# Moving the MLP's statistics, root, normalisations and quantisations within the last steps of a step-driven kernel

### Which function is being tuned?

```python
xn = layernorm(x)
h0 = ln(xn, g1, b1)
attn = windowed_attention(h0) @ Wp_a + bp_a        # 16 heads, band of 128 keys
ssm = linear_attention(h0) @ Wo_s + bo_s           # causal, ratio num / den
x1 = xn + (attn + ssm) @ Wo + bo
h = ln(x1, gm, bm)                                 # moments, inverse root, normalisation
mlp = gelu(h @ W1 + b1m) @ W2 + b2m
ffn = fake_fp8(xn) @ fake_fp8(weight).T + bias     # scales from the largest |xn|, |weight|
out = x + x1 + mlp + ffn
```

### What does the change do?

The moments (`stats`) are taken one batch at a time, at s = 42, 47 and 48. The variances and the root's first guess come at s = 49, and all three rounds at s = 51, behind `normalise(13)`, which the loop has at the start of that step; DVE, not ACT, then normalises batch 0 (`norm_tokens(0)`). Quantising the weight moves from s = 50 to 52, batches 0 to 2 from 52, 53, 55 to 55, 56, 57, and batch 3 from s = 56 into the tail. ACT's `norm_hidden(1)` moves from s = 54 to 55, `norm_hidden(2)` from 55 into the tail. In the tail `feed(0)` comes behind `contract(0, 1)`, `normalise(15)` ahead of `feed_out(0)`, and the transposes and copies follow.

```diff
@@ -75,10 +75,11 @@
     KEEP_AT = {-7: 2, -6: 2, -5: 3, -4: 3, -2: 3, -1: 3, 0: 2, 1: 2}
 
     AMAX_AT = (B - 2) * NT + 6
-    QUANT_W_AT = NTILE - 6
-    QUANT_AT = [NTILE - 4, NTILE - 3, NTILE - 1, NTILE]
-    STATS_AT = (B - 2) * NT + MIX_AT + 1
-    NORM_AT = [NTILE - 4, NTILE - 2, NTILE - 1]
+    QUANT_W_AT = NTILE - 4
+    QUANT_AT = [NTILE - 1, NTILE, NTILE + 1]
+    STATS_AT = [(B - 1) * NT, (B - 1) * NT + 5, (B - 2) * NT + MIX_AT + 1]
+    ROOT_AT = NTILE - 5
+    NORM_AT = [ROOT_AT, NTILE - 1]
     EXPAND_AT = {NTILE - 1: (0, 0), NTILE: (0, 1)}
     RE = 4
     RL = 3
@@ -743,22 +744,23 @@
                     turn_quantised_weight()
                 if s == QUANT_AT[0] + 2:
                     turn_quantised(0)
-                for b in range(B - 1):
+                for b in range(2):
                     if s == NORM_AT[b] + 1:
                         turn_hidden_in(b)
                 if s in EXPAND_AT:
                     pe.wait_ge(w1_ready, 1)
                     expand(*EXPAND_AT[s])
 
-            feed(0)
             expand(1, 0)
             to_tokens(B * N - 1)
             contract(0, 0)
             contract(0, 1)
+            feed(0)
             expand(1, 1)
             to_columns(B * N - 1)
+            turn_hidden_in(2)
+            contract(1, 0)
             turn_quantised(1)
-            contract(1, 0)
             mix(B - 1)
             contract(1, 1)
             turn_quantised(2)
@@ -1268,20 +1270,20 @@
                     wait_misc_full(act, "wqT")
                     nc.scalar.activation(wqT[:, :], misc_of("wqT")[:, 0:C // 2].bitcast(BF16), ACT.Copy)\
                         .then_inc(misc_free("wqT"), 1)
-                if s == QUANT_AT[0] + 3:
-                    quantised_turned(0)
-                for b in range(B - 1):
-                    if s == NORM_AT[b]:
-                        norm_hidden(b)
-                    if b < 2 and s == NORM_AT[b] + 2:
+                if s == NORM_AT[1]:
+                    norm_hidden(1)
+                for b in range(2):
+                    if s == NORM_AT[b] + 2:
                         columns_in(b)
 
             gelus(0, 0)
             save_acc(B * N - 1)
-            columns_in(2)
+            quantised_turned(0)
             gelus(0, 1)
+            norm_hidden(2)
             gelus(1, 0)
             save_columns(B * N - 1)
+            columns_in(2)
             quantised_turned(1)
             gelus(1, 1)
             quantised_turned(2)
@@ -1623,25 +1625,28 @@
                     quantise(wq[:, :], wf[:, :], fscale[:, 1:2], P, wq_ready)
 
                 tokens = slice(0, (B - 1) * N)
-                if s == STATS_AT:
-                    wait_misc_drained(dve, ("mix", B - 2))
-                    stats(x1_all, 0, (B - 1) * N, False)
-                if s == STATS_AT + 1:
+                for b in range(B - 1):
+                    if s == STATS_AT[b]:
+                        wait_misc_drained(dve, ("mix", b))
+                        stats(x1_all, b * N, (b + 1) * N, False)
+                if s == ROOT_AT - 2:
                     step(variances(tokens, 1))
-                if STATS_AT + 1 <= s < STATS_AT + 4:
-                    inverse_root(tokens, 1, s == STATS_AT + 1, 1)
-                if s == STATS_AT + 3:
+                    inverse_root(tokens, 1, True, 0)
+                if s == ROOT_AT:
+                    inverse_root(tokens, 1, False)
+                    norm_tokens(0)
                     dve.wait_ge(xn_ready, B - 1)
                     nc.vector.scalar_tensor_tensor(out=shift[:, 0, tokens], in0=mv[:, tokens, 0], scalar=-1.0,
                                                    in1=rs[:, 0, tokens], op0=ALU.mult, op1=ALU.mult)\
                         .then_inc(h_root, 1)
-                for b in range(B):
+                for b in range(B - 1):
                     if s == QUANT_AT[b]:
                         quantise_tokens(b)
 
             last = slice((B - 1) * N, B * N)
+            normalise(B * N - 1)
             feed_out(0)
-            normalise(B * N - 1)
+            quantise_tokens(3)
             finish(0)
             add_mix(B - 1)
             wait_misc_drained(dve, ("mix", B - 1))
```

### What did one profiled run look like?

One profiled execution on the slowest core, in us unless ns is written; L12 is line 12 of the kernel. 1 busy time (PEld: TensorE's weight loads), 2 busy tenths in 40 slices (PEclk: granted clock), 3 DMA queues, 4 the chain that ended last, 5 costly groups with the idle time before them and its releaser, 6 DMA issues.

```text
span 269.2 us, 8418 instructions
## 1 busy us (share of the span) xinstructions
PE 224.2 (83%) x3237; PEld 153.0 (57%) x3241; DVE 184.2 (68%) x827; ACT 175.3 (65%) x304; POOL 156.1 (58%) x203
## 2 busy tenths in 40 slices
PE   4996777988789868987987898599789297999994
PEld 4753343555567545755754575376557165579754
DVE  7858995759966374796647479958667997732532
ACT  5387357989657867975776787456777369753530
POOL 8052405778687767468787645768666647430053
PEclk9999799999979999997999999689999959999999
DMA  5637543350362035004304400440000500001012
GB/s 150 173 100 194 148 133 89 102 140 4 94 166 67 12 103 140 4 26 130 88 15 110 114 21 15 108 123 2 6 5 2 160 2 0 2 4 39 0 39 80
DMA packets 26258, 19.56 MB, mean 73 GB/s; under 512 B 4453, under 2 KB 26090, under 8 KB 26218
## 3 DMA queue, kind: packets, MB, share of 16 engines
q1 hardware_dynamic: 24770, 18.88, 25.6%
q10 hardware_dynamic: 1448, 0.14, 0.4%
HBM read 3.42 MB, written 1.05 MB: 17 GB/s over the span
## 4 chain that ended last, share of the span: by engine, by line
PE 49%; DVE 24%; ACT 17%; issue 7%; DMA 1%; ACTq 0%; DVEq 0%
DVE masked_s L1436 8%; ACT pe_ring L1086 6%; PE acc L489 6%; PE acc L646 5%; PE sc L627 5%; PE sc L449 4%; PE acc L504 4%; PE sc L468 4%; PE sc L431 2%; PE misc L362 2%; PE misc L525 2%; PE misc L388 2%; ACT pl_ring L1093 2%; PE acc L516 2%; PE misc L532 2%
## 5 line engine op out<-in xcount | busy, mean ns | idle before, releaser
L1436 DVE CUSTOM_DVE_ANT_0 masked_s<-sc,mask_band 128x192 bf16<-128x192 f32 x192 | 56.9, 352 | 27.2 <-PE sc L431 26.6
L1086 ACT ACTIVATE pe_ring<-sc 128x1024 f32<-128x1024 f32 x56 | 57.5, 1027 | 13.6 <-PE sc L449 13.2
L938 POOL TENSOR_SCALAR_AFFINE_SELECT pe_ring<-pe_ring 128x512 f32<-128x512 f32 x48 | 31.2, 649 | 38.1 <-ACT pe_ring L1086 37.9
L946 POOL TENSOR_SCALAR_AFFINE_SELECT pl_ring<-pl_ring 128x1024 f32<-128x1024 f32 x32 | 35.3, 1104 | 12.0 <-ACT pl_ring L1093 11.9
L1093 ACT ACTIVATE pl_ring<-sc 128x1024 f32<-128x1024 f32 x32 | 32.8, 1024 | 14.3 <-PE sc L468 14.2
L489 PE MATMUL acc<-pe_ring,v 128*32 128x128 f32 x896 | 38.3, 291 | 0.0
L940 POOL TENSOR_SCALAR_AFFINE_SELECT pe_ring<-pe_ring 128x512 f32<-128x512 f32 x48 | 31.8, 662 | 0.0
L489 PEld LDWEIGHTS acc<-pe_ring,v 128*32 128x32 f32 x896 | 22.2, 113 | 8.4 <-issue 1.9
L449 PE MATMUL sc<-stack 64*128 64x128 bf16 x448 | 23.5, 227 | 3.0 <-DVE maxc L1436 3.0
L449 PEld LDWEIGHTS sc<-stack 64*128 64x128 bf16 x448 | 13.5, 97 | 17.8 <-issue 16.5
L504 PE MATMUL acc<-pl_ring,v 128*32 128x128 f32 x512 | 22.1, 296 | 0.0
(11 more groups left out here) (195 smaller groups left out, 467.7 us busy)
## 6 DMA issues: line engine op xcount, KB each, us to landing
stack<-parts SPq DMA_DIRECT2D x96, 128.0 KB, 2.5
stack<-zeros SPq DMA_DIRECT2D x11, 128.0 KB, 2.8
rest<-L_attn_x SPq DMA_DIRECT2D x4, 256.0 KB, 4.0
out<-phi_q SPq DMA_DIRECT2D x4, 256.0 KB, 2.3
xn_all<-L_attn_x SPq DMA_DIRECT2D x3, 256.0 KB, 4.6
w<-L_attn_W SPq DMA_DIRECT2D x2, 256.0 KB, 3.1
xn_all<-L_attn_x SPq DMA_DIRECT2D x4, 64.0 KB, 1.9
stack<-c_cols SPq DMA_DIRECT2D x16, 16.0 KB
```

What stands on the lines that cost most here:

```text
L938: pool.affine_select(out=prev, in_=prev, pattern=[[0, 4], [-1, C]], compare_op=ALU.is_gt, fill=0.0, base=0, channel_multiplier=1)
L946: pool.affine_select(out=p, in_=p, pattern=[[0, 8], [1, C]], compare_op=ALU.is_ge, fill=0.0, base=0, channel_multiplier=-1).then_inc(lin_m ...
L1086: nc.scalar.activation(dst, src, ACT.Exp).then_inc(sc_free(use), 1)
L1436: ins = nc.vector.tensor_tensor_reduce(out=masked_s[:, g % 2, o:o + w], in0=sc_of(use)[:, o:o + w], in1=mask, scale=1.0, scalar=2 * NEG, o ...
```

### How fast was the old version?

| | |
|---|---|
| median of 3 runs | 270.07 us |
| the profiled execution's own time | 270.87 us |
| its span | 269.2 us |
| PE busy | 224.2 us (83%) |
| DVE busy | 184.2 us (68%) |
| ACT busy | 175.3 us (65%) |
| POOL busy | 156.1 us (58%) |
| chain that ended last | PE 49%, DVE 24%, ACT 17%, issue 7% |

### What did the forecast say?

DVE's order was taken to bound the kernel where the change acts. The terms, -5.9 + 2.3 - 1.4 - 0.7 + 0.4 = -5.3 us, gave 264.8 us, between 262.3 and 268.0.

### Did it help?

Change in run time: -1.2%.

| | before | after |
|---|---|---|
| median | 269.68 us (4 runs, 268.72 to 270.75) | 267.34 us (4 runs, 265.44 to 271.43) |
| ratio, 95% interval | | 0.9876 (0.9834 to 0.9918) |
| the profiled execution's own time | 270.87 us | 267.02 us |
| its span | 269.2 us | 265.3 us |
| PE / DVE / ACT / POOL busy | 224.2 / 184.2 / 175.3 / 156.1 us | 224.4 / 187.1 / 173.8 / 154.4 us |

What follows compares the result with a forecast made beforehand.

Steps and rivals of the forecast that it cites:

- PE's wait for unit 13 goes: Two thirds of the moments and the root's rounds leave DVE's work ahead of unit 13's normalisation; PE's 5.93 us wait goes.
- a new wait for batch 0's rows: At s = 52 PE, there about 212.3 us, waits for DVE's normalised batch 0 at 213.5 to 215.5: 1 to 3 us.
- the slow clock behind the wait halved: After the idle stretch PE works about 6 us at clock 0.53, costing up to 2.8 us; halving it wins 1.4 us.
- PE's waits for ACT at the loop's end and in the tail: ACT, full behind the slow stretch, loses 1.7 us of normalisation and a copy ahead of the last steps; 0.7 us counted.
- earlier moments: Taking two thirds of the moments earlier, at steps where DVE waits, costs about 0.4 us.
- What is gained ahead of 231 us reaches the end, and the tail's new orders leave each operand early: PE is full from 231 us, so earlier gains should reach the end; tail PE work unchanged, operands some microseconds early.

### Why the forecast had the direction right and the size too large

The kernel became 3.3 us faster (ratio 0.9876, 0.9834 to 0.9918); forecast was 5.3 us, and the measured 267.34 us lies inside the range of 262.3 to 268.0. **The main cause of the gain is that DVE's list of work ahead of unit 13's normalisation became shorter, above all as DVE takes the moments one batch at a time: that part alone gave a ratio of 0.9911 (0.9876 to 0.9947).** It takes 2.1 us off the list (2.40 + 0.91 us of moments become 0.86 + 0.38), and PE's wait for unit 13 (block 1 of the last batch) fell from 5.93 to 4.49 us. **What held the gain down is the rest of that same list**: the root, batch 0's normalised rows and the quantised weight, for the first two of which PE now stops 3.91 us, where it stopped 5.93 us for unit 13. That is 2.02 us less; about 1.2 us came from waits for ACT.

The forecast's sum, term by term, in us against the two traces:

| term | forecast | measured |
|---|---|---|
| PE's wait for unit 13 goes | -5.9 | -5.93 |
| a new wait for batch 0's rows | +2.3 | +3.91 |
| the slow clock behind the wait halved | -1.4 | about -0.1 (6.0 us at 0.53 became 5.6 at 0.52) |
| PE's waits for ACT at the loop's end and in the tail | -0.7 | -1.2 (-1.96 in the loop, +0.73 in the tail) |
| earlier moments | +0.4 | 0.0 (24.40 us in both from the division of unit 10 to unit 13's transposes) |
| sum | -5.3 | -3.4 by the terms, -3.16 by the two traces |

- *Unit 13's wait goes.* Right. The transposes of unit 13 back start at 209.22 us, with no wait.
- *The new wait is 1 to 3 us, 2.3 taken.* **This is one of two steps that missed.** The rows came at 214.87 us, inside the 213.5 to 215.5 that were forecast; but PE was there at 211.0 and not at 212.3 us. The 212.3 stood on no row: after the change PE did the two steps' work ahead of that point in 1.8 us of uninterrupted work behind unit 13's transposes back (209.22 to 211.0 us). With one round of the root left in place of three, the wait fell to 2.46 us and the ratio to 0.9779 (0.9715 to 0.9843), so this wait is on the path.
- *The slow clock is halved.* **The other miss.** That a shorter hole (a stretch in which PE stands still) costs less clock in proportion was assumed from no row. The granted clock was at its lower level for 6.8 us before the change and for 6.8 us after it; it fell at 214.9 us in the one and at 213.5 us in the other, and 5.8 and 5.4 us of that was PE's work.
- *ACT gives 0.7 us, as it loses 1.7 us of normalisation and a copy.* It gave more, and only in part for a shown reason. In the loop PE had waited 1.27 us and 0.83 us for ACT's copies out of `misc`, and does so no more; in the tail a wait of 0.73 us for ACT's GELU is new. The two normalisations that the change moved behind the last exponential are not what gained: with them put back PE waited 0.82 us for ACT in the loop and no longer 0.73 us in the tail, and from unit 13 to the end the kernel took 57.97 us against 57.84. With the moments alone split, both old waits are still there. What is left is batch 0's normalisation, now on DVE, and the later transpose and copy of batch 0's quantised tokens; these were not tried one by one.
- *The early moments cost 0.4 us.* They cost nothing: at s = 42 and 47 they fall into time in which DVE waited for PE.
- *What is gained ahead of 231 us reaches the end, and the tail's new orders leave each operand early.* Right but for ACT's GELU: PE's new wait of 0.73 us for it took that much back in the tail.

That the result lies inside the range is partly luck: the two steps that missed were each off by 1.3 to 1.6 us the same way, and the terms of ACT and of the moments by 0.5 and 0.4 the other way, which took back a third of it.

How much of a trace's gain is waits, and how much the clock, shows in PE's time from unit 13's transposes to the end, in us:

| kernel | to the end | PE without work | PE busy | lower level behind the hole | ratio |
|---|---|---|---|---|---|
| before | 61.00 | 12.20 | 48.80 | 6.8 | 1 |
| the change | 57.84 | 8.92 | 48.92 | 6.8 | 0.9876 |
| the moments alone split | 58.36 | 10.69 | 47.67 | 3.4 | 0.9911 |
| the change, one round of the root | 56.19 | 7.75 | 48.44 | 3.4 | 0.9779 |
| the change, rounds ahead of unit 13 | 57.72 | 9.29 | 48.43 | 3.4 | 0.9880 |
| the change, ACT's normalisations back | 57.97 | 9.01 | 48.96 | 6.8 | 0.9907 |
| the change, batch 0's rows asked for later | 61.05 | 11.43 | 49.62 | 6.8 | 1.0045 |
| the change, rows and weight asked for later | 56.55 | 9.50 | 47.05 | none | 0.9830 |

Each of these but the ratio is of a single trace. Most of the difference in PE's busy time goes with the length of the slow stretch, which no edit set; the column without work is the one that the edits aimed at. The moments alone took 1.51 us of it and the whole change 3.28.

Having the root's rounds behind unit 13, not ahead of it, is worth nothing by itself. With the rounds put ahead of unit 13 the ratio was 0.9880 (0.9791 to 0.9969), and PE waited 3.98 us for unit 13 and none for batch 0's rows, where the change has 0 and 3.91. What counts is the length of DVE's list up to the last operand that PE asks for in those steps, not what stands where in it. And that length is not fixed. The root's operations on 12 columns take 0.17 us when POOL stands still, and 0.55 to 1.01 us when it masks: but for the first, each of the longer ones starts 0.10 us behind the start of a POOL operation and ends with it. The Trainium skill, *SBUF — State Buffer*, section "Who interferes with whom", says that an instruction of VectorE with two inputs in SBUF contends with GpSimd's reads, and that with a shared port the first to issue holds it for its whole instruction. By that rule a small operation that comes just behind a mask lasts until the mask ends; the trace agrees, at 0.55 us beside masks of 0.63 us and 1.01 us beside one of 1.09 us.

This has a consequence. When PE stops, POOL stops soon after, DVE speeds up, and the hole closes itself in part. When PE was let run past the rows (its transposes, and ACT's copy of them, two steps later), DVE's third round took 0.55, 0.55 and 1.01 us instead of three times 0.17, PE stopped 5.05 us for the quantised weight further down the list, and the kernel was no faster than before any change: ratio 1.0045 (1.0000 to 1.0090). Of the 2.51 us that PE then had more without work than with the change, the longer wait on DVE's list is 1.14 us; a further 1.51 us is a wait ahead of `expand`, whose operand is ACT's later copy of the rows, so the ratio does not price the later request alone. With the weight's transpose two steps later as well, PE's wait for the rows was 2.49 us and the ratio 0.9830 (0.9741 to 0.9919); there the slow stretch was absent, and PE's time without work no less than with the change (9.50 against 8.92 us).

Open: what sets whether the lower level lasts 6.8 us, 3.4 us or does not come, as the length of the hole does not. Whether the root, or the weight's quantisation, moved ahead to steps where DVE waits for PE would take the hole away; that was not tried. Nor was the rest of the change without the split moments.

### What carries over to other kernels?

When one engine stops for an operand far down another's list, take work off the list ahead of it and put it where that engine waits anyway; then look at the next operand that is asked for from the same list, since its wait is what the gain shrinks to. Reordering within the list renames the wait. Asking for an operand later is no gain if another one behind it is then asked for first, or if its copy then comes late for its reader. Price small DVE operations with operands in SBUF by what they take beside POOL's masks, not alone. And before a gain in one trace is put down to a wait, split it into the engine's time without work and its busy time.

### What did the runs show of the hardware that I had not expected?

- A DVE operation of 0.17 us takes 0.55 to 1.01 us when it starts just behind one of POOL's masks, and ends with the mask; so does the plain `tensor_scalar` of 128 columns (1.07 us beside a mask of 1.09 us, 0.28 to 0.29 us alone). POOL's own masks stay at 0.63 to 0.64 and 1.09 us. DMA traffic is not the cause: batch 0's normalisation took 2.60 us beside masks in a stretch in which the DMA engines' share was 0.00. In a chain of nine such operations behind unit 13 the first six took 4.1 us and the last three 0.6. The two operations of DVE that read PSUM did not change: unit 13's reciprocal and product took 0.36 and 0.42 us both beside masks (after the change) and alone (before it).
- The slow stretch at TensorE's lower level (1.2 GHz, a granted clock of 0.50) did not follow the length of the hole around whose end it began. It lasted 6.8 us with holes of 5.93, 5.05 and (twice) 3.91 us, 3.4 us with holes of 4.49, 3.98 and 2.46 us, and did not come with one of 2.49 us. The first lines are the change and the split moments, stretches cut where the clock fell and rose; the last two are the hole of 2.49 us and what follows it, in the kernel with both transposes later:

```profile
213.49:220.31 6.82, 5.39 (x73) 3.83 (x77) 2.62 (x12) 2.31 (x3) 1.42 (x3) 0.50 0.02 4
```

```profile
214.47:217.87 3.40, 3.11 (x43) 2.15 (x43) 3.16 (x10) 2.11 (x5) 0.63 (x1) 0.50 0.02 6
```

```profile
215.82:218.30 2.48, 0.00 (x0) 0.00 (x0) 2.48 (x6) 0.93 (x2) 2.26 (x3) 1.00 0.00 0
218.30:226.00 7.70, 5.89 (x87) 3.71 (x88) 7.21 (x16) 3.58 (x8) 3.07 (x3) 1.00 0.01 2
```

The columns are the stretch, its length, the busy time and count of PE, its weight loads, DVE, ACT and POOL, then the clock, the share of the DMA engines and GB/s.
